# Normalisations and set-up parts of a small audio tower, moved into the blocks that follow them

**Profile.** The page is one execution under the profiler, slowest core; times in us unless marked ns, Lnnn a source line. Parts: engine busy times, 40 slices in busy tenths (PEclk is TensorE's granted clock), DMA queues, the critical chain, the costliest instruction groups (busy, mean ns, idle before and its releaser), DMA issues. The chain is left out here.

```text
span 2831.5 us, 37161 instructions
## 1 busy us (share of the span) xinstructions
PE 2410.7 (85%) x12115; PEld 849.0 (30%) x12115; DVE 2368.6 (84%) x2441; ACT 1500.2 (53%) x2800; POOL 1942.2 (69%) x1479
## 2 busy tenths in 40 slices
PE   6888888888888888888888888977889897899898
PEld 2222222222222222222222222311563534532522
DVE  6999999999999999999999999999445556722556
ACT  4445454444454444555555456644565565655565
POOL 5999999999999999999999999999110002100000
PEclk8999999999999999999999999999999999999999
DMA  4222222232322222223222222331100005400000
GB/s 154 80 88 78 86 80 89 76 89 77 87 85 80 85 80 85 77 82 115 83 90 82 81 65 77 86 90 50 74 1 1 1 1 140 117 1 1 1 1 12
DMA packets 100170, 192.75 MB, mean 68 GB/s; under 512 B 16528, under 2 KB 49552, under 8 KB 99344
## 3 DMA queue, kind: packets, MB, share of 16 engines
q1 hardware_dynamic: 99984, 190.46, 22.5%
HBM read 159.13 MB, written 15.14 MB: 62 GB/s over the span
## 5 line engine op out<-in xcount | busy, mean ns | idle before, releaser
L636 POOL TENSOR_TENSOR ssm_weighed<-ssm_state,ssm_c_rep 128x750 f32<-128x750 f32 (+2 forms) x960 | 1358.7, 1433 | 82.3 <-DVE ssm_state L583 79.0
L531 ACT ACTIVATE work<-work,a_neg 128x750 f32<-128x750 f32 (+3 forms) x960 | 784.4, 818 | 685.9 <-PE work L335 679.3
L335 PE MATMUL work<-ssm_stack,ssm_weights 96*128 96x512 bf16 (+3 forms) x2867 | 717.5, 333 | 322.3 <-DVE ssm_state L583 306.1
L583 DVE TENSOR_TENSOR_SCAN ssm_state<-work,ssm_dbx 128x750 f32<-128x750 f32 (+2 forms) x576 | 902.9, 1594 | 11.5 <-ACT work L531 6.0
L385 PE MATMUL ysum<-ssm_weighed,ssm_weights 128*64 128x375 f32 (+1 forms) x3584 | 798.2, 524 | 0.0
L583 DVE TENSOR_TENSOR_SCAN ssm_state<-work,ssm_pool_dbx 128x750 f32<-128x750 f32 (+2 forms) x384 | 615.8, 1604 | 4.9 <-ACT work L533 4.0
L626 POOL TENSOR_TENSOR ssm_pool_dbx<-ssm_rows_in,ssm_b_rep 128x750 f32<-128x750 f32 (+2 forms) x384 | 547.1, 1425 | 28.5 <-DMA ssm_rows_in<-dx_rows 28.3
L566 DVE TENSOR_TENSOR ssm_dbx<-work,ssm_b_rep 128x750 f32<-128x750 f32 (+2 forms) x576 | 496.4, 862 | 18.4 <-PE work L335 18.1
L335 PEld LDWEIGHTS work<-ssm_stack,ssm_weights 96*128 96x128 bf16 x2867 | 182.5, 98 | 1081.5 <-DVE ssm_state L583 688.7
L385 PEld LDWEIGHTS ysum<-ssm_weighed,ssm_weights 128*64 128x64 f32 x3584 | 180.5, 137 | 284.2 <-issue 255.4
L484 ACT ACTIVATE ssm_part<-ysum 128x375 bf16<-128x375 f32 (+1 forms) x136 | 65.6, 483 | 123.0 <-PE ysum L329 123.0
(11 more groups left out here) (476 smaller groups left out, 2506.5 us busy)
## 6 DMA issues: line engine op xcount, KB each, us to landing
ssm_rows_in<-dx_rows SPq DMA_DIRECT2D x614, 187.5 KB, 3.3
ssm_stack<-ssm_part SPq DMA_DIRECT2D x144, 93.8 KB, 3.0
ssm_rows_in<-dx_rows SPq DMA_DIRECT2D x52, 187.0 KB, 3.3
ssm_rows_in<-dx_rows SPq DMA_DIRECT2D x102, 93.5 KB, 2.7
skewL<-atL2pad SPq DMA_DIRECT2D x16, 282.0 KB, 3.0
dx_rows<-ssm_delta_x SPq DMA_DIRECT2D x12, 375.0 KB, 2.5
atL2sh<-skewL SPq DMA_DIRECT2D x16, 280.5 KB, 3.6
skewL<-atL2pad SPq DMA_DIRECT2D x16, 267.3 KB
```

The lines of the kernel that those rows point to most:

```text
L335: mm = pe.matmul(work[:, start + a:start + b], selector[:, 128 * (k % 16):128 * (k % 16) + 128], stack[gr.i % 2][k // 16][:, 2 * h + t, a: ...
L531: op = act.activation(later, later, ACT.Exp, scale=a_neg[:, PAIRS * gr.layer + k:PAIRS * gr.layer + k + 1])
L583: dve.tensor_tensor_scan(state[u % RING][:, 0:gr.width], work[:, at:at + gr.width], source[:, 0:gr.width], 0.0, ALU.mult, ALU.add).then_in ...
L636: pool.tensor_tensor(weighed[u % PAST][:, 0:gr.width], state[u % RING][:, 0:gr.width], repeated(c_rep, gr, h), ALU.mult).then_inc(weighed_ ...
```

**Timings so far.**

- median of three runs: 2836.61 us (2836.4 to 2839.18)
- profiled execution, time / span: 2833.43 us / 2831.5 us
- mean granted TensorE clock: 0.974
- busy share PE / DVE / ACT / POOL: 85% / 84% / 53% / 69%
- first and last normalisation begin at: 1993.1 us, 2818.1 us

**Reference program.**

```python
def _layernorm(x, axis=-1, eps=1e-05):
    m = jnp.mean(x, axis=axis, keepdims=True)
    v = jnp.var(x, axis=axis, keepdims=True)
    return (x - m) / jnp.sqrt(v + eps)
...
    h = _L0_tok_ref(x, L0_tok_A_log, L0_tok_D, L0_tok_W_dbc, L0_tok_W_dt, L0_tok_b_dt)
    h = h + _L0_attn_ref(_layernorm(h, axis=-1), L0_attn_W_qkv, L0_attn_b_qkv, L0_attn_W_proj, L0_attn_b_proj)
    h = h + _L0_ffn_ref(_layernorm(h, axis=-1), L0_ffn_gamma, L0_ffn_beta, L0_ffn_Wr, L0_ffn_br, L0_ffn_W1, L0_ffn_b1, L0_ffn_W2, L0_ffn_b2)
...
```

**Modification.** The normalisation becomes a class, `Normed`, whose parts for each engine are called at the beginning of the attention or expert block, ahead of that block's own program, in PSUM banks of the block that it doesn't need yet. The set-up block of an attention is put in front of the same program. Every step goes by single chunks, with the variance matmul of a chunk behind the centring of the next; consumers wait for the chunks that they read. The filler matmuls of the normalisations and set-up blocks and the table load at the start of each normalisation are left out; an expert block with Gelu loads the table of logarithm and exponential at its end. The closing normalisation keeps a block of its own and stores four pieces instead of two. Removed lines of `norm` and of the old set-up block can be seen in the kernel above and are mostly cut here.

```diff
+class Normed:
+
+
+    def __init__(self, post, ctx, sem, tag, src, dst, centred, var, scale_shift=None, add_to=None):
+        sb = lambda name, n: ctx.enter_context(post.nc.sbuf_tensor(f"{tag}_{name}", [128, n], F32))
+        self.w, self.src, self.dst, self.centred, self.var = post.w, src, dst, centred, var
+        self.scale_shift, self.add_to = scale_shift, add_to
+        again = scale_shift and add_to is None
+        self.one_more, self.bias = (1.0 + EPS, EPS * EPS) if again else (1.0, EPS)
+        self.squares = [sb(f"squares{c}", CHUNK) for c in range(CHUNKS)]
+        self.rstd = [sb(f"rstd{c}", CHUNK) for c in range(CHUNKS)]
+        self.eps = sb("eps", 1)
+        self.centred_ready, self.squared, self.var_ready, self.logged, self.rstd_ready, self.eps_ready, self.scaled, self.written = (
+            sem("norm_" + n) for n in ("centred", "squared", "var", "logged", "rstd", "eps", "scaled", "written"))
+
+    def on_tensor(self, pe):
+        for c in range(CHUNKS + 1):
+            if c < CHUNKS:
+                pe.matmul(self.centred[c], self.w("centre"), self.src[:, columns(c)], start=True,
+                          stop=True).then_inc(self.centred_ready, 1)
+            if c:
+                pe.wait_ge(self.squared, c)
+                pe.matmul(self.var[c - 1], self.w("mean"), self.squares[c - 1][:, :], start=True,
+                          stop=True).then_inc(self.var_ready, 1)
+
+    def on_scalar(self, act):
+        def square(c):
+            act.wait_ge(self.centred_ready, c + 1)
+            act.activation(self.squares[c][:, :], self.centred[c], ACT.Square).then_inc(self.squared, 1)
+
+        square(0)
+        square(1)
+        act.wait_ge(self.eps_ready, 1)
+        for c in range(CHUNKS):
+            act.wait_ge(self.var_ready, c + 1)
+            act.activation(self.rstd[c][:, :], self.var[c], ACT.Ln, bias=self.eps[:, 0:1], scale=self.one_more).then_inc(self.logged, 1)
+            act.wait_ge(self.logged, c + 1)
+            act.activation(self.rstd[c][:, :], self.rstd[c][:, :], ACT.Exp, scale=-0.5).then_inc(self.rstd_ready, 1)
+            if c + 2 < CHUNKS:
+                square(c + 2)
+
+    def on_vector(self, dve):
+        dve.memset(self.eps[:, :], self.bias).then_inc(self.eps_ready, 1)
+        for c in range(CHUNKS):
+            dve.wait_ge(self.rstd_ready, c + 1)
+            if self.scale_shift is None:
+                dve.tensor_tensor(self.dst[:, columns(c)], self.centred[c], self.rstd[c][:, :], ALU.mult).then_inc(self.written, 1)
+                continue
+            gamma, beta = (self.w(n) for n in self.scale_shift)
+            target = self.dst[:, columns(c)] if self.add_to is None else self.rstd[c][:, :]
+            dve.scalar_tensor_tensor(target, self.centred[c], gamma, self.rstd[c][:, :], ALU.mult, ALU.mult).then_inc(self.scaled, 1)
+            dve.wait_ge(self.scaled, c + 1)
+            if self.add_to is None:
+                dve.tensor_scalar(target, target, beta, None, ALU.add).then_inc(self.written, 1)
+            else:
+                dve.scalar_tensor_tensor(self.add_to[:, columns(c)], target, beta, self.add_to[:, columns(c)], ALU.add,
+                                         ALU.add).then_inc(self.written, 1)
+
+
 class Post:
...
-    def norm(self, src, dst, again=None, closing=None, loaded=None):
+    def closing(self, src, gamma, beta, hidden, out):
...
+            ps = ctx.enter_context(self.nc.psum_tensor("last_norm", [128, 2 * CHUNKS, PIECE], F32))
+            norm = Normed(self, ctx, sem, "last", src, None, [ps[:, c, 0:CHUNK] for c in range(CHUNKS)],
+                          [ps[:, CHUNKS + c, 0:CHUNK] for c in range(CHUNKS)], (gamma, beta), hidden)
+            out_done = sem("out")
+            with self.nc.Block() as block:
...
-                        keep_busy(pe, 6 if again else 4, var[:, 0, 0:CHUNK], self.w("centre"), src[:, cols(0)])
+                    norm.on_tensor(pe)
                 @block.scalar
                 def _(act):
-                    act.preload_act_table_set(LOG_AND_EXP)
...
-                        act.activation(rstd[g][:, :, :], rstd[g][:, :, :], ACT.Exp, scale=-0.5).then_inc(rstd_ready, 1)
+                    norm.on_scalar(act)
...
-                    dve.memset(eps[:, :], bias).then_inc(eps_ready, 1)
+                    norm.on_vector(dve)
+
...
@@ -879,6 +893,10 @@
             O = O_bank[:, 0:G * TOK].rearrange("p (g n) -> p g n", g=G)
             M = ps("M", [128, PIECE])
             V = M
+            var_at = [(1, 0), (1, 1), (0, 0), (0, 1)] if pos else [(0, 0), (0, 1), (1, 0), (1, 1)]
+            norm = Normed(self, ctx, sem, tag, hidden, xn,
+                          [M[:, 0:CHUNK], O_bank[:, 0:CHUNK], T[:, 0, 0:CHUNK], T[:, 1, 0:CHUNK]],
+                          [S[k][:, j, 0:CHUNK] for k, j in var_at], scale_shift)
             set_up, prepared, pos_proj = sem("set_up"), sem("prepared"), sem("pos_proj")
...
-            with nc.Block() as block:
-                self.phases.clear_before(block)
-
-                @block.gpsimd
-                def _(pool):
...
-                        dve.tensor_copy(bias[:, 0:1], self.w(L + "bq")).then_inc(prepared, 1)
-
-                if not pos:
-                    @block.tensor
-                    def _(pe):
-                        keep_busy(pe, 2, S[0][:, 0, 0:CHUNK], self.w("centre"), xn[:, 0:CHUNK])
-
+            SET_UP = 4 + (NI if pos else 0)
+            PREPARED = 3 if L == "L1" else 2
+            if pos:
+                PREPARED = 3 + H
+
+            def begin_pool(pool):
+                for free in (*pos_copied, *pos_stored, v_placed, o_copied, added_in,
+                             pos_added, exped, turned, turned_a, turned_v, valued):
+                    pool.sem_inc(free, SLACK)
+                for p in range(2):
+                    for t in range(2):
+                        pool.memset(vz[p][t][:, :, :], 1.0 if late else 0.0).then_inc(set_up, 1)
                 if pos:
-                    @block.tensor
-                    def _(pe):
-                        pe.matmul(M[:, 0:TOK], self.w(L + "wpos"), self.w(L + "pe"), start=True, stop=True).then_inc(pos_proj, 1)
-                        keep_busy(pe, 2, S[0][:, 0, 0:CHUNK], self.w("centre"), xn[:, 0:CHUNK])
-
-                    @block.scalar
-                    def _(act):
-                        act.wait_ge(pos_proj, 1)
-                        act.activation(posT[:, :], M[:, 0:TOK], ACT.Copy).then_inc(pos_proj, 1)
+                    for m in range(NI):
+                        pool.memset(padded[m][:, :, 0:1], 0.0).then_inc(set_up, 1)
+                pool.wait_ge(prepared, PREPARED)
+
+            def begin_tensor(pe):
+                if pos:
+                    pe.matmul(S[0][:, 1, 0:TOK], self.w(L + "wpos"), self.w(L + "pe"), start=True, stop=True).then_inc(pos_proj, 1)
+                    pe.wait_ge(pos_proj, 2)
+                norm.on_tensor(pe)
+                if pos:
+                    pe.wait_ge(prepared, PREPARED)
+
+            def begin_vector(dve):
+                if L == "L1":
+                    dve.reciprocal(rscale[:, :], self.w("L1scale")).then_inc(prepared, 1)
+                    dve.wait_ge(prepared, 1)
+                    dve.tensor_scalar(mask[:, :], self.w(L + "mask"), rscale[:, 0:1], None, ALU.mult).then_inc(prepared, 1)
+                else:
+                    dve.tensor_copy(mask[:, :], self.w(L + "mask")).then_inc(prepared, 1)
+                if pos:
+                    dve.tensor_tensor(bias[:, 0:1], self.w(L + "bq"), self.w(L + "u"), ALU.add).then_inc(prepared, 1)
+                    dve.tensor_tensor(bias[:, 1:2], self.w(L + "v"), self.w(L + "u"), ALU.subtract).then_inc(prepared, 1)
+                    dve.wait_ge(pos_proj, 2)
+                    for v in range(H):
+                        dve.tensor_scalar(pos_heads[:, v, :], posT[:, :], self.w(L + "mask", v, 1), None,
+                                          ALU.mult).then_inc(prepared, 1)
+                else:
+                    dve.tensor_copy(bias[:, 0:1], self.w(L + "bq")).then_inc(prepared, 1)
+                norm.on_vector(dve)
+                dve.wait_ge(prepared, PREPARED)
+                dve.wait_ge(set_up, SET_UP)
+
+            def begin_scalar(act):
+                if pos:
+                    act.wait_ge(pos_proj, 1)
+                    act.activation(posT[:, :], S[0][:, 1, 0:TOK], ACT.Copy).then_inc(pos_proj, 1)
+                norm.on_scalar(act)
+                act.wait_ge(prepared, PREPARED)
             n_items, per_turn = 8 * NI, 2 * NI
             V_AHEAD = 3 if a["proj"] else 2
...
@@ -1018,6 +1039,7 @@
                      S[(y + 1) % 2][0:n, h, 0:NE * TOK].rearrange("p (v n) -> p v n", v=NE)).then_inc(pos_copied[h], 1)
             with nc.Block() as block:
+                self.phases.clear_before(block)
...
@@ -1028,6 +1050,7 @@
                             free = settle(pool, SLACK + b + 1 - RX)
```

(66 more changed lines are left out.)

**Effect.** New time over old: 0.9872, so faster.

| | before | after |
|---|---|---|
| median of four executions | 2836.51 us (2834.97 to 2839.18) | 2801.16 us (2795.78 to 2803.74) |
| span of the profiled execution | 2831.5 us | 2798.1 us |
| first centring matmul of the first attention | 1993.07 us | 1993.44 us |
| from there to the end of the span | 838.4 us | 804.7 us |
| mean granted TensorE clock | 0.974 | 0.971 |

The ratio is 0.9872, 95% interval 0.9857 to 0.9886: 32 to 41 us faster. All of it lies behind the scan.

A forecast was written before the change was run, and what follows sets the result against it. It took the kernel to be bound by latency where the change acts, on one serial normalisation chain between blocks; attention 17.8, experts 10 and closing about 2 us sum to 29.8 us, giving 2807 us, between 2797 and 2818.

The forecast's parts named there:

- The chain that bounds the stretch: Between two blocks: every engine waits on centring to product, barrier and next work; 13.1 us before last attention, 11.7 us before last experts.
- Twelve steps of ScalarE in 7.5 us: Normalisation: single-chunk steps of 0.52 us, 6.3 us, plus 0.85 us to first centred chunk and 0.35 us for a variance wait.
- the table load and the fillers: Normalisations and set-up block: table load and separate set-up block with its filler matmuls said to be gone; no size given.
- The sum: Whole kernel: gains in four attention blocks, four expert blocks and the closing normalisation, together 29.8 us.
- 4 x 4.45 = 17.8 us: Four attention blocks: first score at about 8.65 us, 4.45 us sooner in each, 17.8 us.
- experts at 10 us: Four expert blocks: last gate starts at about 9.0 us, 2.7 us sooner; 10 us over all four.
- the closing part at 2 us: Closing normalisation: runs the same chain and gives about 2 us.
- 2.5 us as the mean of four blocks: Expert blocks: mean gain per block, taken beside 2.7 us for the last one, giving 10 us.
- The way to the other side, the clock: TensorE without fillers: lower clock, centring matmul 818 instead of 475 ns, adds 43 us, for 2850 us; chance of slower 0.03.
- 60 us of matmul-bound work: TensorE at the lower clock: amount of work taken to run at that rate, adding 43 us.

**Why the prediction was right, and which of its steps were not.**

The kernel became 35 us faster, from 2836.5 to 2801.2 us; forecast were 2807 us, 30 us faster, within 2797 to 2818.

**The main cause.** The head of each block no longer waits behind the whole normalisation and a block boundary. Each expert block and each attention used to wait for both, and an attention for a separate set-up block as well. With the normalisation put back into a block of its own, everything else of the change kept and the filler matmuls restored, the kernel took 2833.5 us against 2838.1 us of the kernel before beside it (ratio 0.9987, interval 0.9961 to 1.0013): no gain that can be told from zero. With the blocks merged, but the copies and gate matmuls waiting for all four chunks, and fillers, it took 2815.6 us (ratio 0.9919). The change itself, in which they wait for their own chunks and no fillers are needed, has 0.9872. So about 19 us come from the merging (0.9987 to 0.9919 of 2838 us) and about 13 us from the consumption by chunks (0.9919 to 0.9872), each uncertain by some 10 us either way. The first score of the last attention shows both steps: in these three kernels it came 13.45, 10.82 and 8.58 us after the first centring matmul. Two things blur the split. In the first of the three the fillers held the next block back by 0.75 us (the last gate began at 9.21 us, without fillers at 8.46 us), which over eight blocks is up to 6 us by an estimate (8 x 0.75). And what the boundary and the set-up are each worth was not measured.

**The chain that bounds the stretch: right.** It was said that every engine waits there on one serial chain. In the last attention the first score moved from 13.13 to 8.58 us after the first centring matmul, forecast 8.65; in the last experts the first gate operation moved from 11.71 to 9.16 us, forecast 9.0.

**Twelve steps of ScalarE in 7.5 us: right; what they are worth: wrongly put.** The forecast put four squares, logarithms and exponentials of one chunk at 0.52 us each and the waits ahead of them at 1.2 us together. The last exponential ended at 7.42 us. But it had ended at 7.48 us before. The text listed the table load and the fillers among what is gone, as if that were time. Taken out of the kernel before by themselves they made it 10 us slower (ratio 1.0035, interval 1.0020 to 1.0050), with the last exponential at 7.49 us: the 1.28 us load ran beside the centring matmuls. The Trainium skill, page "ScalarE: Activation LUTs", section "What ACT_TABLE_LOAD costs", gives about 2.66 us for a switch of tables, about 1.28 us of it the load and the rest a drain. By an estimate from that page nine loads on the path would be 24 us; the traces agree with the 1.28 us of the load, but show the first square in the same moment as its end and no change of the chain.

**The sum: one term too small, one met in part by luck.** Attention was put at 4 x 4.45 = 17.8 us and gave 21.8 us; experts at 10 us gave 9.7, the closing part at 2 us gave 2.3. The last attention was taken for all four, and it gave 4.6 us. The first, whose score had come 15.2 us after the first centring matmul and came at 10.4 us, gave 5.8 us, the third, with its positions, 7.2 us (part of it, 1.0 us, moved ahead of its first centring matmul into the time counted for the experts). The experts' 10 us rested on 2.5 us as the mean of four blocks, for which no row stood. Over the four blocks the first gate operation came 12.9 us sooner, and the blocks kept 9.7 us of it. Of the 12.9 us, 1.7 us are no gain of the change: in the profiled execution of the kernel before, TensorE had centred for the second expert block at a granted clock of 0.57, and the last exponential there ended at 9.17 instead of 7.48 us.

**The way to the other side, the clock: real, and only in part avoided.** It was feared that without fillers TensorE is granted its lower level, 1.2 instead of 2.4 GHz, and that this adds 43 us. The lower level does come: in the kernel before without fillers TensorE was idle for 3.57 us ahead of the last gate matmuls, which then ran at a granted clock of 0.57 and took 4.74 instead of 2.84 us. With blocks merged and consumers waiting for all chunks the gate matmuls took 5.14 us at 0.52 behind an idle time of 1.89 us, and nearly the whole gain was lost (2830.9 us, ratio 0.9989). Three fillers there brought the clock back to 1.00, the gate to 2.84 us, and 18.6 us of the stretch behind the scan. The changed kernel has no fillers, but its gate matmuls come chunk by chunk between the variance matmuls. Over its four gates the granted clock was 0.73, 0.87, 1.00 and 1.00; it was 0.64, 1.00, 1.00 and 1.00 in the kernel before, and 0.50, 0.50, 0.50 and 0.57 in that kernel without fillers. So its schedule does much of the fillers' work, not all of it: behind each of its gates the clock stood at 0.50 to 0.53 for 3 us, also in the last block, where it had been 1.00 before. Of the 2.55 us by which the last gate came sooner, that block kept 1.96 us. Taking each window of 10 us behind the scan as a mix of the two levels (an estimate), TensorE stood at the lower one for 62 us in the changed kernel, 60 us in the kernel before and 106 us in that kernel without fillers. The size in the prediction, 43 us, took 60 us of matmul-bound work, for which no row stood, and was not seen anywhere: 46 us more at the lower level came with 10 us more time, and the largest loss measured is the 18.6 us that fillers gave back. Whether the changed kernel would gain from fillers was not run. The Trainium skill, page "TensorE: Matmul & The Clock Gate", section "What's actually happening", has the clock at half or full rate by how busy TensorE has been; the granted 0.50 and 1.00 here agree, and the values between can be read as windows with both.

**The order of the steps.** With the steps in the old order inside the merged blocks the kernel took 2817.6 us, 16 us more than the changed one. On the trace attention lost only 1.9 us of this and the closing part 2.0 us; the experts lost 8.6 us. There the gates, behind idle times of 1.4 to 1.9 us, ran at a granted clock of 0.60 to 0.79 instead of 0.73 to 1.00, and some 1.6 us of the loss come from a low clock in one normalisation. That the fine order helps mainly by keeping TensorE occupied is what these rows suggest; it is not shown, since this kernel with fillers was not run.

**What to carry to other kernels.**

Ahead of a block boundary, look for the engine that waits longest behind it and ask which work it waits for could be issued before the boundary: here nearly the whole gain came from that, while the chain in front stayed as long as it was (7.48 us before, 7.42 us after). Before counting a removed instruction as time, check that the chain ends earlier without it; here a table load beside the chain cost nothing, and the fillers beside it paid for the clock: without them the kernel was 10 us slower. When waits are moved, look for the idle time of TensorE that they make: here the matmuls behind it paid, with 5.14 instead of 2.84 us for the last gate.

**What the runs showed of the hardware.**

In the kernel with merged blocks whose gate matmuls wait for all four chunks, an idle time of 1.89 us, behind a normalisation in which TensorE had been busy for 2.5 of 3 us, was followed by more than 10 us at about half the clock (0.52 and 0.58), though TensorE was full of work in them. With three fillers in the gap the gate ran at 1.00. An idle time is not all that comes before a fall: in that kernel with fillers, and no gap, the clock still fell to 0.62 in the 3 us behind the last gate, and behind all four gates of the changed kernel to 0.50 to 0.53. What brings these falls on was not found.

The clock also stayed low in a stretch full of work: in the profiled execution of the kernel with the normalisation in its own block and fillers it stood at 0.50 for 40 us of an attention, with TensorE busy in all of each 5 us window, and the block took 67.3 us instead of about 54. Beside the experiments, executions of the kernel before ran from 2828 us (mean granted clock 0.973 to 0.976) to 2851 us (0.962), so a good part of the scatter of this kernel goes with TensorE's clock; what starts such a stretch was not found.
